# Feed-forward stage of a four-stage kernel: picked dots kept in PSUM, exponentials written to another buffer, and another order of TensorE's products

**Profiler page.** One profiled execution on the slowest core, in us unless ns is written; L12 is line 12 of the kernel. 1 busy time (PEld: TensorE's weight loads), 2 busy tenths in 40 slices (PEclk: granted clock), 3 DMA queues, 4 the chain that ended last, 5 costly groups with the idle time before them and its releaser, 6 DMA issues.

```text
span 796.8 us, 13109 instructions
## 1 busy us (share of the span) xinstructions
PE 666.5 (84%) x3588; PEld 546.7 (69%) x3589; DVE 599.3 (75%) x1435; ACT 388.6 (49%) x750; POOL 472.1 (59%) x428
## 2 busy tenths in 40 slices
PE   6898397988777887777886799999835999999994
PEld 5785174676555676555675678888625899999993
DVE  3786999999999999999999358899854455545540
ACT  3442575765666765666766445555510333223321
POOL 2114678766787666787677416777621555566551
PEclk9999789988889988889989799999955999999998
DMA  6522000000000000000000065656020111111120
GB/s 235 198 76 67 0 1 0 1 1 1 0 0 0 0 0 0 0 0 0 0 1 0 1 232 185 197 171 225 22 69 13 38 52 54 55 52 47 46 48 8
DMA packets 19729, 41.73 MB, mean 52 GB/s; under 512 B 4014, under 2 KB 12207, under 8 KB 19057
## 3 DMA queue, kind: packets, MB, share of 16 engines
q1 hardware_dynamic: 14400, 26.24, 10.2%
q0 software_dynamic: 3312, 8.13, 3.7%
q10 hardware_dynamic: 1984, 6.98, 2.5%
HBM read 37.14 MB, written 5.11 MB: 53 GB/s over the span
## 4 chain that ended last, share of the span: by engine, by line
PE 49%; DVE 28%; issue 13%; DMA 5%; POOL 2%; ACT 1%; DVEq 1%; SPq 0%; POOLq 0%; ACTq 0%
PE bank L1294 8%; DVE region L592 7%; DVE region L584 7%; PE bank L1160 6%; PE bank L1104 5%; PE table_dots L1280 4%; DMA region<-tokens,index_in 4%; DVE xn L347 3%; PE bank L1280 3%; PE bank L1153 3%; PE bank L1212 2%; PE bank L1043 2%; PE bank L1214 2%; DVE region L586 2%; PE bank L1194 2%
## 5 line engine op out<-in xcount | busy, mean ns | idle before, releaser
L431 POOL TENSOR_TENSOR region<-region 128x1024 f32<-128x1024 f32 x64 | 153.9, 2434 | 10.0 <-ACT region L928 10.0
L592 DVE TENSOR_TENSOR region<-region 128x1088 f32<-128x1088 f32 x64 | 156.8, 2452 | 0.0
L352 POOL TENSOR_TENSOR rstd<-ve,neg_half 128x1 f32<-128x1 f32 x71 | 39.3, 554 | 166.8 <-DVE ve L343 166.8
L901 ACT ACTIVATE region<-region,rz 128x1088 f32<-128x1088 f32 x64 | 75.2, 1201 | 64.4 <-DVE region L592 64.4
L440 POOL TENSOR_TENSOR region<-region 128x1088 f32<-128x1088 f32 x32 | 81.4, 2546 | 30.9 <-ACT region L901 30.9
L1294 PE MATMUL bank<-region 128*128 x368 | 83.4, 380 | 0.8 <-DVE region L822 0.8
L1104 PE MATMUL bank<-region 128*128 128x256 f32 x256 | 82.0, 479 | 0.8 <-DVE xs L600 0.8
L584 DVE SCALAR_TENSOR_TENSOR region<-region,table_dots 128x1024 f32<-128x1024 f32 x64 | 81.3, 1271 | 1.0 <-issue 0.8
L1153 PE MATMUL bank<-ident,region 128*128 128x128 f32 x128 | 28.2, 393 | 56.6 <-DVE region L630 56.6
L1294 PEld LDWEIGHTS bank<-region 128*128 128x128 f32 x368 | 68.1, 190 | 9.5 <-issue 1.2
L1104 PEld LDWEIGHTS bank<-region 128*128 128x128 f32 x256 | 61.9, 250 | 18.0 <-issue 6.7
(11 more groups left out here) (197 smaller groups left out, 1476.0 us busy)
## 6 DMA issues: line engine op xcount, KB each, us to landing
region<-in_w SPq DMA_DIRECT2D x32, 512.0 KB, 4.8
ctxb<-in_ctxT SPq DMA_DIRECT2D x32, 128.0 KB, 2.1
xs<-in_x SPq DMA_DIRECT2D x16, 128.0 KB, 2.3
tokens<-xs SPq DMA_DIRECT2D x16, 128.0 KB, 4.4
region<-in_demb ACTq DMA_DIRECT2D x1, 1024.0 KB, 4.9
region<-in_wup ACTq DMA_DIRECT2D x1, 1024.0 KB, 4.7
region<-in_wdn ACTq DMA_DIRECT2D x1, 1024.0 KB, 5.5
region<-in_uemb ACTq DMA_DIRECT2D x1, 1024.0 KB, 4.8
```

Of the source, the lines that this page charges most:

```text
L431: pool.tensor_tensor(grid[:, r, h, 0:HID].rearrange("p (a b) -> p a b", b=NK), simS[:, r, h * NK:h * NK + NX].unsqueeze(2).to_broadcast([P ...
L592: dve.tensor_tensor(picked[:, r, h], picked[:, r, h], grid[:, r, h], ALU.mult).then_inc(b["zz"], 1)
L901: act.activation(picked[:, q, h], picked[:, q, h], ACT.Silu, scale=rz[:, q, h:h + 1])\
```

**Starting point.**

| quantity | before |
|---|---|
| time, median of 3 runs | 799.61 us (798.88 to 800.79) |
| profiled execution, span | 796.8 us |
| PE busy | 666.5 us (84%) |
| PEld busy | 546.7 us (69%) |
| DVE busy | 599.3 us (75%) |
| ACT busy | 388.6 us (49%) |
| POOL busy | 472.1 us (59%) |
| chain that ended last | PE 49%, DVE 28%, issue 13%, DMA 5% |

**Reference program.**

```python
def _L0_ffn_ref(hidden_states, W_up, W_down, W_q, keys, down_embed, up_embed):
    # HEADS = 4, NUM_KEYS = 64, K = 8, NUM_EXPERTS = 1024
    q = jnp.einsum('btd,ed->bte', hidden_states, W_q)
    q = q.reshape(b, t, 2, h, n).transpose(2, 0, 1, 3, 4)
    sim = jnp.einsum('pbthn,hkpn->pbthk', q, keys)
    scores_xy, idx_xy = jax.lax.top_k(sim, K)
...
    all_scores = (sx[..., :, None] + sy[..., None, :]).reshape(b, t, h, K * K)
    all_idx = (ix[..., :, None] * nk + iy[..., None, :]).reshape(b, t, h, K * K)
    scores, pk = jax.lax.top_k(all_scores, K)
    indices = jnp.take_along_axis(all_idx, pk, axis=-1)
    de = down_embed[indices]
    ue = up_embed[indices]
    w = jax.nn.silu(jnp.einsum('btd,bthkd->bthk', hidden_states, de) * jax.nn.softmax(scores, axis=-1))
    experts_states = jnp.einsum('bthk,bthkd->btd', w, ue)
    dense = jnp.einsum('bti,di->btd', jax.nn.silu(jnp.einsum('btd,id->bti', hidden_states, W_up)), W_down)
    return dense + experts_states

x = x + jnp.tanh(g_ffn[0]) * _L0_ffn_ref(_layernorm(x, axis=-1), ...)
```

**Change tried.** A head's picked dots go to two PSUM banks (`kept_dots`) and no longer to `picked`; one buffer serves all heads in turn. ACT's exponentials read `grid` and write `picked`, and wait for the grid and no longer for the pick. DVE multiplies `kept_dots` with `picked` head by head, so picks and products alternate; the 64 further columns of all four heads are picked and weighed in one operation each. The two banks come from the dense layer, whose two halves now share bank 6, its sum moving to bank 7, and the transposes go to banks 0 and 1. On PE the second up half comes behind the first dense half, and the dots of the next tile come last in the step.

```diff
--- before.py
+++ after.py
@@ -101,10 +101,9 @@
 
         banks = [ctx.enter_context(nc.psum_tensor(f"bank{i}", [P, BANK], F32)) for i in (0, 1)]
         table_dots = ctx.enter_context(nc.psum_tensor("table_dots", [P, HID], F32))
-        banks += [None, None]
-        banks += [ctx.enter_context(nc.psum_tensor(f"bank{i}", [P, BANK], F32)) for i in (4, 5, 6, 7)]
-        banks[2] = table_dots[:, 0:BANK]
-        banks[3] = table_dots[:, BANK:HID]
+        kept_dots = ctx.enter_context(nc.psum_tensor("kept_dots", [P, HID], F32))
+        banks += [table_dots[:, 0:BANK], table_dots[:, BANK:HID], kept_dots[:, 0:BANK], kept_dots[:, BANK:HID]]
+        banks += [ctx.enter_context(nc.psum_tensor(f"bank{i}", [P, BANK], F32)) for i in (6, 7)]
 
 
 
...
@@ -578,18 +578,39 @@
 
                 if h == 0:
                     dve.wait_ge(b["dots"], s + 1)
-                    wait(dve, b["st"], 2 * (s - 1))
+                    if isinstance(s, int) and s == 0:
+                        dve.wait_ge(a["ex"], T)
+                        dve.wait_ge(a["pts"], T)
                 dve.wait_ge(b["grid"], HEADS * s + h + 1)
-                least = top[:, r, h, TOP - 1:TOP]
-                dve.scalar_tensor_tensor(out=picked[:, r, h, 0:HID], in0=grid[:, r, h, 0:HID], scalar=least,
+                wait(dve, b["zz"], HEADS * s + h)
+                dve.scalar_tensor_tensor(out=kept_dots[:, :], in0=grid[:, r, h, 0:HID], scalar=top[:, r, h, TOP - 1:TOP],
                                          in1=table_dots[:, :], op0=ALU.is_ge, op1=ALU.mult).then_inc(b["pick"], 1)
-                dve.scalar_tensor_tensor(out=picked[:, r, h, HID:GRID], in0=grid[:, r, h, HID:GRID], scalar=least,
-                                         in1=table_dots[:, HID - 1:HID].to_broadcast([P, PAIRS]),
-                                         op0=ALU.is_ge, op1=ALU.mult).then_inc(b["pick"], 1)
+
+            def maxes(s, r, heads):
+                for h in heads:
+                    first, second = h * NK, BANK // 2 + h * NK
+                    dve.max(top_x[:, r, h], simS[:, r, first:first + NK])
+                    dve.max(top_y[:, r, h], simS[:, r, second:second + NK])
+                    dve.max(top_c[:, r, h], simS[:, r, first + NX:first + NK]).then_inc(b["mx"], 1)
+
+            def pick_tails(s, r):
+
+                dve.tensor_tensor(kept_tail, grid[:, r, :, HID:GRID],
+                                  top[:, r, :, TOP - 1:TOP].to_broadcast([P, HEADS, PAIRS]), ALU.is_ge)\
+                   .then_inc(b["tailp"], 1)
+
+            def weigh_tails(s, r):
+                dve.wait_ge(b["tailp"], s + 1)
+                dve.wait_ge(b["ex"], HEADS * s + HEADS)
+                dve.scalar_tensor_tensor(out=picked[:, r, :, HID:GRID], in0=kept_tail,
+                                         scalar=table_dots[:, HID - 1:HID], in1=picked[:, r, :, HID:GRID],
+                                         op0=ALU.mult, op1=ALU.mult).then_inc(b["tailz"], 1)
 
             def weigh(s, r, h):
                 dve.wait_ge(b["ex"], HEADS * s + h + 1)
-                dve.tensor_tensor(picked[:, r, h], picked[:, r, h], grid[:, r, h], ALU.mult).then_inc(b["zz"], 1)
+                dve.wait_ge(b["pick"], HEADS * s + h + 1)
+                dve.tensor_tensor(picked[:, r, h, 0:HID], kept_dots[:, :], picked[:, r, h, 0:HID], ALU.mult)\
+                   .then_inc(b["zz"], 1)
 
             def step_b(t, q, live):
 
@@ -597,49 +618,59 @@
                 L, F, B1, B2, FIN = (k in live for k in range(5))
                 if FIN:
                     dve.wait_ge(b["y"], t - 3)
-                    dve.scalar_tensor_tensor(out=x_at(t - 4), in0=banks[6][:, 0:D], scalar=gate[:, 2:3],
+                    dve.scalar_tensor_tensor(out=x_at(t - 4), in0=banks[7][:, 0:D], scalar=gate[:, 2:3],
                                              in1=x_at(t - 4), op0=ALU.mult, op1=ALU.add).then_inc(b["x"], 1)
                 if L:
                     dve.wait_ge(a["x"], t + 1)
-                    ln_stats(dve, x_at(t), q, t + T, b["ve"])
+                    dve.bn_stats(stats[:, q, :], x_at(t)).then_inc(ln_bn, 1)
                 if B1:
                     pick(p, q, 0)
+                if L:
+                    held(dve, ln_bn, t + T + 1)
+                    dve.bn_aggr(mv[:, q, :], stats[:, q, :]).then_inc(ln_ag, 1)
+                if B1:
+                    pick_tails(p, q)
+                if B1:
+                    weigh(p, q, 0)
+                if L:
+                    dve.wait_ge(ln_ag, t + T + 1)
+                    dve.tensor_scalar(ve[:, q:q + 1], mv[:, q, 1:2], EPS_LN, None, ALU.add).then_inc(b["ve"], 1)
+                if B1:
                     dve.wait_ge(b["e8"], p + 1)
                     dve.tensor_reduce(zsum[:, q], e8[:, q].rearrange("p (h k) -> p h k", k=TOP), AX.X, ALU.add)\
                        .then_inc(b["z"], 1)
                     pick(p, q, 1)
                     dve.wait_ge(b["z"], p + 1)
                     dve.reciprocal(rz[:, q], zsum[:, q]).then_inc(b["rz"], 1)
-                    pick(p, q, 2)
-                    pick(p, q, 3)
+                    weigh_tails(p, q)
+                    weigh(p, q, 1)
                 if L:
                     if isinstance(t, int) and t < 2:
                         dve.wait_ge(a["xT"], T)
                     wait(dve, b["xT"], t - 1)
                     ln_apply(dve, xn[:, q], x_at(t), q, t, b["rstd"], b["xn"])
                 if B1:
-                    weigh(p, q, 0)
+                    pick(p, q, 2)
                 if B2:
                     dve.wait_ge(b["sum2"], s + 1)
                     dve.tensor_reduce(tail[:, r:r + 1], picked[:, r, 0, HID - 1:GRID], AX.X, ALU.add)\
                        .then_inc(b["tail"], 1)
                 if B1:
-                    weigh(p, q, 1)
+                    weigh(p, q, 2)
                 if B2:
                     dve.wait_ge(b["tail"], s + 1)
                     dve.tensor_copy(picked[:, r, 0, HID - 1:HID], tail[:, r:r + 1]).then_inc(b["last"], 1)
                 if F:
                     held(dve, b["simS"], f + 1)
-                    for h in range(HEADS):
-                        first, second = h * NK, BANK // 2 + h * NK
-                        dve.max(top_x[:, r, h], simS[:, r, first:first + NK])
-                        dve.max(top_y[:, r, h], simS[:, r, second:second + NK])
-                        last = dve.max(top_c[:, r, h], simS[:, r, first + NX:first + NK])
-                    last.then_inc(b["mx"], 1)
+                    maxes(f, r, (0, 1))
                 if B1:
-                    weigh(p, q, 2)
+                    pick(p, q, 3)
                 if F:
-                    dve.wait_ge(b["mx"], f + 1)
+                    maxes(f, r, (2, 3))
+                if B1:
+                    weigh(p, q, 3)
+                if F:
+                    dve.wait_ge(b["mx"], HEADS * f + HEADS)
                     wait(dve, b["ex"], HEADS * (f - 1))
                     y = top_y[:, r].unsqueeze(2).to_broadcast([P, HEADS, TOP, TOP])
                     dve.tensor_tensor(cand[:, r].rearrange("p h (i j) -> p h i j", j=TOP),
@@ -652,9 +683,6 @@
                     for h in range(HEADS):
                         last = dve.max(top[:, r, h], cand[:, r, h])
                     last.then_inc(b["t8"], 1)
-                if B1:
-                    weigh(p, q, 3)
-                if F:
                     dve.wait_ge(b["t8"], f + 1)
                     dve.tensor_scalar(nm[:, r], top[:, r, :, 0], -1.0, None, ALU.mult).then_inc(b["nm"], 1)
                     wait(dve, b["e8"], f - 1)
@@ -897,9 +925,17 @@
 
 
             def silu(p, q, h):
+                if h == 0:
+                    act.wait_ge(b["tailz"], p + 1)
                 act.wait_ge(b["zz"], HEADS * p + h + 1)
                 act.activation(picked[:, q, h], picked[:, q, h], ACT.Silu, scale=rz[:, q, h:h + 1])\
                    .then_inc(b["act"], 1)
+
+            def sims(f, r):
+                act.wait_ge(b["sim"], f + 1)
+                wait(act, b["grid"], HEADS * (f - 1))
+                wait(act, b["mx"], HEADS * (f - 1))
+                act.activation(simS[:, r], banks[1][:], ACT.Copy).then_inc(b["simS"], 1)
 
             def step_b(t, q, live):
                 f, p, s, r = t - 1, t - 2, t - 3, 1 - q
@@ -917,35 +953,30 @@
                 if B1:
                     act.wait_ge(b["d8"], p + 1)
                     act.activation(e8[:, q], d8[:, q], ACT.Exp).then_inc(b["e8"], 1)
-                    act.wait_ge(b["pick"], 2 * HEADS * p + 2)
-                    act.activation(grid[:, q, 0], grid[:, q, 0], ACT.Exp, bias=nm[:, q, 0:1]).then_inc(b["ex"], 1)
-                    act.wait_ge(b["pick"], 2 * (HEADS * p + 1) + 2)
-                    act.activation(grid[:, q, 1], grid[:, q, 1], ACT.Exp, bias=nm[:, q, 1:2]).then_inc(b["ex"], 1)
-                if F:
-                    act.wait_ge(b["sim"], f + 1)
```

(86 more changed lines are left out.)

**Predicted.** A loop of waits between PE and VectorE was taken to bound each tile: 2.1 us saved, 2.2 and some 3 us lost, about 3 us more, 42 us over 14 tiles, less a third. Forecast 828 us, between 794 and 848.

**Outcome.** Slower: a run takes 0.60% more time than it did.

The changed kernel takes 804.39 us (median of five runs, 802.37 to 804.81) against 799.61 us. Its time is 1.0060 times that of before, with a 95% interval from 1.0034 to 1.0087. That is 4.8 us more; 28 us were forecast.

What follows compares the result with a forecast made beforehand.

Steps and rivals of the forecast that it cites:

- VectorE's part: First pick to PE's release, 13.5 us before: work falls 2.1 us to 11.4, waits for exponentials add some 3 us.
- The dots on the loop: On PE the dots follow the up-embedding products; the first pick starts 3.8 us after these, not 1.6: 2.2 us more.
- PE's way back: PE's transposes, dense half and up-embedding products, 8.8 us before; a shorter wait may keep the clock up: a third off.
- The sum: All terms of a steady tile: about 3 us more, 42 us over 14 full tiles, before a third comes off.
- The stall that binds: VectorE's first weighing waits for the first exponential (7.2 us after the products), the tails for the fourth (11.4): some 3 us.
- The loop sets the pace, and no engine is full: In a steady tile of 23.9 us, a loop of waits through PE and VectorE sets the pace; no engine is full.

**Why the prediction was wrong: the mechanism was right, the sum was 2 us a tile too long.**

In a steady tile the engines wait for one another in a loop: TensorE (PE) ends a tile's products; VectorE picks and weighs the next tile's dots, one operation each per head; a small operation of VectorE that stands behind three picks and products in its order releases TensorE, which transposes the weighted dots of an earlier tile, with the heads added up, and takes the second half of the dense layer and the up-embedding products.

The main cause of the outcome: the change moves the dots onto this loop, between the products' end and the first pick, which costs 2.0 us a tile, and the same 2.0 us come out of the loop elsewhere, 0.6 in VectorE's part and 1.5 on TensorE, whose clock is up in every second tile. So a steady tile takes 23.9 us before and after. That the pieces cancel so closely is a coincidence of sizes. What is left, 4.8 us, arises at the end of the stage, where 0.8 us ahead becomes 4.3 us behind by the trace.

- **The dots on the loop: right.** The prediction said that the first pick would start 3.8 us after the products and not 1.6, which costs 2.2 us a tile. The trace shows 3.8 for 1.8, cut at the same operation in both, which is 2.0 us. With only the dots moved last in the kernel before, it took 830.2 us for 798.5, or 26.2 us a tile for 23.9. The order alone is thus worth some 32 us.
- **VectorE's part: mis-sized, and the larger of the two errors.** The prediction put it at 11.4 us of work and 3 us of waits for exponentials, 14.4 us where there had been 13.5. The trace shows 12.97 us, with 1.5 and 1.1 us of waits. The waits came out 0.5 us shorter; the work is 10.4 us and not 11.4. Operations that follow each other start about 0.1 us before the one ahead has ended (a pick from 267.08 lasts 1.29 us, and the next operation starts at 268.28), so the six picks and products took 7.0 us from start to start where 7.7 had been priced, and the normalisation took 1.45 us for 1.86.
- **PE's way back: mis-sized.** The prediction named the clock as a relief and took a third off the sum for it, 1 us a tile. Measured, the way from the transposes to the end of the products fell from 8.6 us to 6.1 and 8.1 us in turn, 7.1 in the mean, which is 1.5 us. The granted clock is 0.71 of full speed in that stretch before, and 1.00 and 0.75 in the two kinds of tiles after. PE's wait right before the transposes shrank, as the prediction had said, from 3.96 us to 0.67 and 1.58: part of it is now filled by half of the up products (3.44 us at 275.93). At the full clock the transposes and the dense half take 1.1 and 1.9 us, at the low one 2.0 and 3.1 or more. With idle products that keep PE busy, the way took 6.1 us in every tile, the changed kernel 790.7 us for 804.4 and the kernel before 787.2 for 798.5, so the low clock was worth 14 and 11 us. The Trainium skill, in "TensorE: Matmul & The Clock Gate", Part 1, says that the throttled clock is the default and that activity releases it; both runs agree, with a mean granted clock of 0.95 where it was 0.91.
- **The sum.** Predicted: 2.2 + 0.9 - 1.0 = 2 us for each of 14 tiles, 28 us. Measured: 2.04 - 0.57 - 1.46 = 0.01 us. VectorE's term was off by 1.5 us, the clock's by 0.5, that of the dots by 0.2, all the same way, and the sum was multiplied by 14. That the kernel still came out slower, as forecast, is luck: it comes from the ends, which the prediction did not price.
- **The ends of the stage: left out.** The prediction multiplied a steady tile and priced nothing at the end. There the kernel before sheds work: its step without a new tile to normalise takes 21.75 us from update to update, the changed one 25.40. Of these 3.65 us, 1.4 lie in the wait for the dots, 1.0 in the picks with their waits for exponentials, and 1.3 behind them, where one small operation of VectorE (`nm`, the negated largest scores) takes 1.58 us beside GpSimd's sum and 0.16 before, where GpSimd is idle; an addition of 256 columns ahead of it takes 2.70 us in both. The last weighted dots reach PE 2.6 us later, and PE, after a wait of 3.9 us, runs the last transposes and dense half 1.7 us slower. With idle products in that one wait the dense half took 1.9 us again and the kernel 802.3 us; the trace shows this part, the times alone don't separate it from noise.
- **The stall that binds is the one for all four exponentials.** The prediction gave the first weighing and the tails (the further columns, weighed for all heads at once) a wait each, as if they added up. With PE's next transposes ahead of the dots the first wait went, and the kernel took 818.2 us: ScalarE then waited 2.75 us for the scores that it copies between its second and third exponential; the tails started only 0.8 us sooner after the first pick and took 1.8 us longer, and VectorE's part grew to 13.4 us. With that copy behind the fourth exponential as well, both waits were gone, VectorE's part fell to 11.4 us, and the kernel took 783.6 us. So the saving on VectorE was there to be had; the order on PE and ScalarE gave most of it back. Of the 35 us between these two runs about four fifths are VectorE's part (2.0 of 2.5 us a tile by the traces) and the rest PE's way.
- **The loop sets the pace, and no engine is full: only just.** VectorE was busy for 22.3 us of a tile of 24.0 before, and with the clock kept up its load took over, at 22.8 us a tile.

**What to carry to other kernels.**

Write the loop of waits down as a sum with its starts and ends read from the timeline, and measure each piece between starts, since lengths of operations in a row overlap. When work moves on an in-order engine, follow every engine that waits behind it to the last of its results that someone needs, not the first. And price the pipeline's last steps apart: an engine that has slack in the steady tile can be the one that ends the stage.

**What the runs showed of the hardware.**

In these traces VectorE's operations with two SBUF inputs take longer while GpSimd works. The weighing of 1088 columns from SBUF took 1.48 us where GpSimd was mostly idle and 2.85 beside its grids; the timeline of before has the former:

```profile
282.34 1.48 DVE L592 TENSOR_TENSOR region<-region 128x1088 f32<-128x1088 f32 x1
```

With one input in PSUM, 1024 columns take 1.21 to 1.23 us, beside GpSimd's work too. What had not been expected is the other side: GpSimd's grids fell from 2434 to 1921 ns each with no change to them. The Trainium skill, in "SBUF — State Buffer", section "Who interferes with whom", says that a VectorE instruction with two SBUF inputs contends with a GpSimd instruction that reads SBUF; the trace agrees, in both directions.

TensorE's clock did not follow the wait next to the work alone: the transposes ran at full speed after a wait of 0.67 us and slowly after one of 1.58 us in the changed kernel, but at full speed after one of 3.47 us in the run with both the transposes ahead of the dots and the copy behind the exponentials. In the next tile of that run, after a wait of 3.43 us, the granted clock was 0.61 over the transposes and the dense half, where it had been 1.00. What decides between the two is not shown.
